# Layer 3 of a recommendation tower with the samples stationary and the weight column streaming

### Which function is being tuned?

```python
# 2048 samples, 26 tables of 128-wide rows, one dense feature vector of 128 per sample
combined = jnp.concatenate([dense[:, None, :], e], axis=1)            # [2048, 27, 128]
inter = jnp.einsum('bnd,bmd->bnm', combined, combined)[:, triu_i, triu_j]   # 351 pairs
h = jnp.concatenate([dense, inter, dense], axis=1)                    # [2048, 607]
h = jnp.maximum(h @ W_top1 + b_top1, 0.0)                             # 512
h = jnp.maximum(h @ W_top2 + b_top2, 0.0)                             # 256
y = h @ W_top3                                                        # [2048, 1], W_top3 is [256, 1]
```

### What does the change do?

In jobs 0 to 6 the operands of layer 3 change sides. Before, a column of W3 (128x1) was the stationary operand and 256 samples of layer 2's output streamed, in two matmuls. After, 128 samples of layer 2's output (128x128) are stationary and the column of W3 streams, in four matmuls, so the result is two columns of 128 values. ScalarE copies 128x2 instead of 1x256, into a place of its own for each job, so its wait for the store before is gone. The store writes 256 values from 128 partitions, two of 4 bytes from each, instead of one row of 1 KB. Job 7 is left as it was, but for the wait that its buffer no longer needs.

```diff
+        y_columns = sb("y_columns", [P, 2 * LAST])
...
             def store_y(job):
                 if job < LAST:
                     sp.wait_ge(tower_copied, step_at("layer3", 0, job) + 1)
+                    sp.dma_start(y[job * GROUP:(job + 1) * GROUP, :].rearrange("(b p) o -> p (b o)", p=P),
+                                 y_columns[:, 2 * job:2 * job + 2], allow_slow_non_contiguous=True).then_inc(y_stored, 16)
                 else:
                     sp.wait_ge(last_copied["layer3"], 1)
-                sp.dma_start(y[job * GROUP:(job + 1) * GROUP, :].rearrange("(a s) o -> a (s o)", a=1), y_row[:]
-                             ).then_inc(y_stored, 16)
+                    sp.dma_start(y[job * GROUP:(job + 1) * GROUP, :].rearrange("(a s) o -> a (s o)", a=1), y_row[:]
+                                 ).then_inc(y_stored, 16)
...
             def layer3(job):
                 k, out = tower("layer3", 0, job)
                 pe.wait_ge(tower_copied, k)
-                for c in range(N2):
-                    mm = nc.tensor.matmul(out[0:1, :], w3s[:, c:c + 1], h2[:, c, :], start=(c == 0), stop=(c == N2 - 1))
+                for b in range(2):
+                    for c in range(N2):
+                        mm = nc.tensor.matmul(out[:, b:b + 1], h2[:, c, b * P:(b + 1) * P], w3s[:, c:c + 1],
+                                              start=(c == 0), stop=(c == N2 - 1))
                 mm.then_inc(tower_done, 1)
...
             def copy_y(job):
                 k = step_at("layer3", 0, job)
                 act.wait_ge(tower_done, k + 1)
-                if job:
-                    act.wait_ge(y_stored, job * 16)
-                nc.scalar.copy(y_row[:], tower_ps[k % 2][0:1, 0:GROUP]).then_inc(tower_copied, 1)
+                nc.scalar.copy(y_columns[:, 2 * job:2 * job + 2], tower_ps[k % 2][:, 0:2]).then_inc(tower_copied, 1)
...
             act.wait_ge(last_done["layer3"], 1)
-            act.wait_ge(y_stored, LAST * 16)
             nc.scalar.copy(y_row[:], last_layer3[0:1, 0:GROUP]).then_inc(last_copied["layer3"], 1)
```

### What did one profiled run look like?

One profiled execution on the slowest core, in us unless ns is written; L12 is line 12 of the kernel. 1 busy time (PEld: TensorE's weight loads), 2 busy tenths in 40 slices (PEclk: granted clock), 3 DMA queues, 4 the chain that ended last, 5 costly groups with the idle time before them and its releaser, 6 DMA issues.

```text
span 395.5 us, 14088 instructions
## 1 busy us (share of the span) xinstructions
PE 358.6 (91%) x6020; PEld 310.1 (78%) x6020; DVE 262.0 (66%) x1033; ACT 154.9 (39%) x289; POOL 260.2 (66%) x264
## 2 busy tenths in 40 slices
PE   0989888869999899999999899997999799999877
PEld 0666677758889798898989889896888789888755
DVE  3999995762839957597748947597666956440330
ACT  2454334162523443353523524243433524344413
POOL 3888887777777777777777777777777777500000
PEclk9999999978999999999999999999999989999989
DMA  7999477222255223462254322462252522400200
GB/s 195 251 238 243 110 204 178 58 55 57 53 155 144 81 56 107 104 173 56 55 158 118 106 54 80 132 173 56 56 148 76 159 52 54 136 0 3 77 2 0
DMA packets 25449, 41.67 MB, mean 105 GB/s; under 512 B 6346, under 2 KB 15698, under 8 KB 25388
## 3 DMA queue, kind: packets, MB, share of 16 engines
q1 hardware_dynamic: 17052, 23.73, 22.2%
q0 software_dynamic: 8192, 16.79, 16.4%
q10 hardware_dynamic: 144, 0.26, 0.3%
HBM read 40.75 MB, written 0.01 MB: 103 GB/s over the span
## 4 chain that ended last, share of the span: by engine, by line
PE 58%; POOL 19%; DVE 9%; issue 6%; DMA 4%; ACT 2%; SPq 0%
PE lookup_ps L321 22%; POOL rows L301 19%; PE gram_ps L348 10%; PE tower_ps L380 8%; DVE one_hot L716 8%; PE tower_ps L388 7%; PE tower_ps L378 4%; PE rows_ps L332 3%; DMA dense_t<-in_dense_cols 3%; DVE work L727 2%; PE tower_ps L395 1%; DMA index<-in_ids_cols 1%; PE lookup_ps L506 1%; PE tower_ps L506 1%; PE rows_ps L513 1%
## 5 line engine op out<-in xcount | busy, mean ns | idle before, releaser
L301 POOL DMA_INDIRECT rows<-in_tbl,index x256 | 259.4, 1013 | 82.0 <-issue 76.5
L716 DVE TENSOR_SCALAR one_hot<-ids_all,row_number 125x256 fp32r<-125x256 int32 (+1 forms) x602 | 196.5, 399 | 67.9 <-PE lookup_ps L321 63.3
L321 PE MATMUL lookup_ps<-one_hot,part_hi 125*128 125x256 f32 (+1 forms) x602 | 167.7, 312 | 14.7 <-DVE part_lo L705 10.2
L321 PE MATMUL lookup_ps<-one_hot,part_lo 125*128 125x256 f32 (+1 forms) x602 | 161.0, 300 | 0.0
L321 PEld LDWEIGHTS lookup_ps<-one_hot,part_hi 125*128 125x128 f32 x602 | 115.6, 192 | 24.8 <-issue 17.0
L321 PEld LDWEIGHTS lookup_ps<-one_hot,part_lo 125*128 125x128 f32 x602 | 116.0, 193 | 3.6 <-issue 0.2
L727 DVE STREAM_TRANSPOSE work<-work 128x32 f32<-128x32 f32 x416 | 54.1, 192 | 48.4 <-ACT work L562 47.9
L537 ACT COPY features<-lookup_ps 128x256 f32<-128x256 f32 x60 | 39.7, 673 | 79.8 <-PE lookup_ps L321 79.8
L348 PEld LDWEIGHTS gram_ps<-features 128*26 128x26 f32 x4096 | 43.4, 104 | 21.3 <-issue 14.1
L348 PE MATMUL gram_ps<-features 128*26 128x26 f32 x4096 | 52.1, 192 | 4.8 <-issue 1.6
L380 PE MATMUL tower_ps<-work,w1z 105*128 105x256 f32 (+1 forms) x168 | 41.9, 385 | 0.0
(11 more groups left out here) (51 smaller groups left out, 121.9 us busy)
## 6 DMA issues: line engine op xcount, KB each, us to landing
ids_all<-in_ids_rows SPq DMA_DIRECT2D x60, 128.0 KB
rows<-in_tbl,index POOLq DMA_INDIRECT x256
ids_all<-in_ids_wide SPq DMA_DIRECT2D x9, 256.0 KB
w1z<-in_w SPq DMA_DIRECT2D x8, 252.0 KB
w1z<-in_w SPq DMA_DIRECT2D x8, 240.0 KB
rows<-in_tbl SPq DMA_DIRECT2D x4, 448.0 KB
w1z<-in_w SPq DMA_DIRECT2D x8, 210.0 KB
work<-in_tbl SPq DMA_DIRECT2D x2, 560.0 KB
```

The lines of the kernel that those rows point to most:

```text
L301: nc.gpsimd.indirect_dma_start(rows[:, k % RING, i, :], None, tables[GATHERED[n]], bass.IndirectOffsetOnAxis(ap=index[:, tile * NG + n:til ...
L321: mm = nc.tensor.matmul(lookup_columns(k), part[:, c, :], one_hot_of(i), start=(c == 0 and part is part_hi[u]), stop=(c == slices[u] - 1 a ...
L716: nc.vector.tensor_scalar(one_hot_of(i), ids_of(k)[0:ROWS, :], row_number[0:ROWS, int(slices[u] != min(slices)), c:c + 1], None, ALU.is_eq ...
```

### What were the times without the change?

| what | before |
|---|---|
| median of 3 executions | 401.56 us |
| lowest to highest | 396.97 to 406.3 us |
| profiled execution, its own time | 397.52 us |
| profiled execution, its span | 395.5 us |
| TensorE matmul busy | 358.6 us (91%) |
| TensorE weight load busy | 310.1 us (78%) |
| VectorE busy | 262.0 us (66%) |
| ScalarE busy | 154.9 us (39%) |
| GpSimd busy | 260.2 us (66%) |

### What was expected?

The prediction took TensorE to bound the kernel around layer 3. Only layer 3's saving counted, with nothing for copy, wait or store: 401.56 - 0.9 = 400.7 us, range 396.5 to 404.5 us.

### What happened to the run time?

Slower: a run takes 9.7% more time than it did.

| what | before | after |
|---|---|---|
| median | 400.94 us (4 executions) | 442.21 us (4 executions) |
| lowest to highest | 396.97 to 406.3 us | 437.45 to 446.53 us |
| ratio, with its 95% interval | | 1.0975 [1.0806, 1.1143] |
| span of the profiled execution | 395.5 us | 437.6 us |
| TensorE matmul busy | 358.6 us | 375.0 us |

The change made the kernel about 10% slower. The span grew by 42.1 us: TensorE is busy for 16.4 us more, and idle for 25.7 us more.

The account below looks back on a forecast made before the run.

Parts of the forecast that it names:

- Layer 3 on TensorE costs 0.72 us instead of 0.85 us, 0.9 us less for seven: Layer 3's matmuls on TensorE: eight weight loads replace four streamed records, saving 0.13 us a job, 0.9 us for seven.
- the 0.8 us that was put as the most: Layer 3 after the change: upper bound for its eight weight loads, from row transposes at about 0.10 us a load.
- The lower bound of 0.06 us a load: Layer 3's weight loads on TensorE: an estimate down to 0.06 us each, so about 0.5 us for layer 3.
- ScalarE's shorter copy and dropped wait give nothing: ScalarE after layer 3: its copy and dropped wait cost nothing before, as it was waiting for TensorE; no gain.
- some 6 us lie between, so I put down nothing: Sync queue: the store in 256 pieces precedes the dense load on the chain by some 6 us; cost taken as nothing.
- The strongest way to slower, 410 us: Sync queue: small pieces delay the dense loads by over 1.2 us in each of seven jobs, giving 410 us.
- The 1.2 us: Sync queue: assumed hold-up per job from the small pieces, over 1.2 us, taken seven times to reach 410 us.
- The range and a chance of 0.06 for slower: Whole kernel: 396.5 to 404.5 us; chances 0.04 faster by over 2%, 0.90 within 2%, 0.06 slower by over 2%.

### Why was the prediction wrong?

The main cause of the 442 us: in seven jobs the 1 KB of results that one partition stored as a row is stored as 256 pieces of 4 bytes from 128 partitions, side by side in device memory, and for about 11 us after such a store other transfers are held up. Five of the seven stores are issued 0.4 us ahead of eight loads of ids and a load of dense features that the next Gram matrices need at once. The dense load takes 5.9 to 11.0 us instead of 3.2 to 3.5, and TensorE stands idle and then runs at a granted clock of 0.50 for some microseconds. Shown by runs: the changed kernel without these stores took 401.48 us (403.95 before); the old layer 3 with stores of this form took 442.98 us; and the changed kernel with the same pieces 512 bytes apart, in a scratch tensor, took 393.66 us, against 398.4 us for the kernel before beside it.

Point by point:

- **Layer 3 on TensorE costs 0.72 us instead of 0.85 us, 0.9 us less for seven.** This term was sized wrong. The loads of 128x128 weights follow each other every (0.98 - 0.19) / 7 = 0.11 us, so eight take 0.90 us, above the 0.8 us that was put as the most. From layer 3's start to the next lookup there are 0.93 us after and 0.95 us before. The lower bound of 0.06 us a load came from no row. That the weight loads come in place of the streamed columns was right, but they come nearly whole: the saving is 0.02 us a job, 0.1 us for seven, too little to see; without the stores the kernel stood at 1.0013 [0.9959, 1.0067] of the one before.
- **ScalarE's shorter copy and dropped wait give nothing.** Right: the copy went from 0.36 to 0.16 us, and the changed kernel without its stores shows no gain from it.
- **The store: "some 6 us lie between, so I put down nothing". This step failed.** The argument had only the time of issue for the cost of the store (0.26 us before; it is 0.40 us after, as harmless as it looked), and expected the disturbance to be over within the 6 us from the store to the dense load behind it. It lasts about 11 us, so both the eight loads of ids and the dense load fall into it: ScalarE waited 32.6 us for dense features instead of 6.8, and VectorE 22.7 us for ids instead of not at all.
- **The strongest way to slower, 410 us.** This was that the small pieces hold up the sync queue by 1.2 us in each of seven jobs, and the dense load with it. It named what happened in part: the queue was held up by 4 to 5 us in three of five turns, and transfers already under way and those of GpSimd's own queue were held up as well. The 1.2 us was what it took to pass 2%, not a size that a row gave. The measured loss is 8.0 us in each of the five turns in which loads follow the store (5.6 to 10.0). Part of it, which the forecast had no term for, is the clock: TensorE was busy for 16.4 us more although layer 3 took no longer, and it stood at the lower clock for some 61 us instead of 13.
- **The range and a chance of 0.06 for slower.** They came from the spread of the kernel before, 397 to 406 us. That spread says how well one kernel repeats, and nothing of a form of store for which no row of the kernel before has an example.

The Trainium skill, "DMA: Bandwidth & Descriptors", section "Rules for kernel authors", says that a non-contiguous last dimension is lowered to one descriptor for each element; the trace agrees, with 1,897 more packets under 512 bytes for seven stores (8243 against 6346), 271 each, where a store has 256 values. The same page's "Specifications" puts the smallest transfer at line rate at 512 bytes, with a read-modify-write below it. Size alone is not what cost the time here: 4-byte pieces that lay 512 bytes apart, in another tensor, cost nothing measurable, and the same pieces side by side 41 us. That neighbouring pieces wait for one another's update of the same stretch of memory would fit both, but no run here shows that step by itself.

### What carries over to other kernels?

When a change turns a matmul's result from a row on one partition into columns over 128 partitions, follow it to the store. The row of 256 values went out as one piece of 1 KB, the columns as 256 pieces of 4 bytes, and the store's short issue time (0.40 us) said nothing of the microseconds that other transfers lose behind it. Look which loads lie within some 11 us of such a store and whether anything waits for them; if so, keep the long form, halve the pieces (128 of 8 bytes gave back most: 410.17 us, with 403.95 us before), or, where the layout of the output allows it, have the values land apart. And when no row of the profile has an example of a new form of transfer, widen the range on the slow side.

### What did the runs show of the hardware?

- In this kernel 256 writes of 4 bytes side by side in device memory held up other transfers for about 11 us; 128 writes of 8 bytes over the same kilobyte, for 5 to 6 us. In that time the core's DMA engines moved as little as 4 GB/s (from 8 to 10 us after a store), where the kernel before moved 159 GB/s as long after its store. Each piece's own packet is recorded as short as any, about 9 ns, so the cost stands only in the records of the others: a packet of a gathered row took up to 6.0 us, where the mean before was 0.24 us.
- A load issued 0.47 us ahead of such a store was held up too (8.51 us), and so were gathers of GpSimd's own queue (the 6.0 us packet above): it is not a matter of one queue's order.
- The same pieces 512 bytes apart, in a scratch tensor, did no harm that can be seen: 393.66 us in one execution (398.4 us for the kernel before), and a wait of 6.0 us for dense features (6.8 us before).
- With one column streaming through 128x128 float32 weights, the weight loads followed each other every 0.11 us, and the eight records of layer 3 with them.
- TensorE's granted clock fell to 0.50 after it had been busy for 3.55 of 8 us, and was back at full speed some 6 us after work went on.
